# Early-fusion transformer block: softmax sums from the exponentials, normalisation with channels on partitions

**Profiler page.** One profiled execution on the slowest core, in us unless ns is written; L12 is line 12 of the kernel. 1 busy time (PEld: TensorE's weight loads), 2 busy tenths in 40 slices (PEclk: granted clock), 3 DMA queues, 4 the chain that ended last, 5 costly groups with the idle time before them and its releaser, 6 DMA issues. The chain is left out here.

```text
span 743.2 us, 12680 instructions
## 1 busy us (share of the span) xinstructions
PE 662.8 (89%) x4153; PEld 482.3 (65%) x4153; DVE 508.4 (68%) x1319; ACT 370.8 (50%) x839; POOL 295.4 (40%) x249
## 2 busy tenths in 40 slices
PE   7799999998999998999996689899899985888785
PEld 5578888886566698999994556566566562444343
DVE  0678888887551225444215779999999999975986
ACT  0366676775311112222212666866866864724774
POOL 0011111110016103211211059889888886850526
PEclk9999999999999999999998899999999998998999
DMA  9900000000316137678624202202202202000003
GB/s 255 348 9 1 0 0 0 0 1 26 104 52 215 31 89 283 209 237 273 219 105 115 100 2 101 100 2 101 100 0 101 100 1 100 1 0 1 0 2 99
DMA packets 21007, 64.80 MB, mean 87 GB/s; under 512 B 4287, under 2 KB 12643, under 8 KB 16995
## 3 DMA queue, kind: packets, MB, share of 16 engines
q1 hardware_dynamic: 18851, 58.48, 23.3%
q0 software_dynamic: 2112, 5.77, 2.5%
HBM read 57.53 MB, written 6.70 MB: 86 GB/s over the span
## 5 line engine op out<-in xcount | busy, mean ns | idle before, releaser
L1368 DVE TENSOR_TENSOR_SCAN arena<-ps,arena 128x452 f32<-128x452 f32 x128 | 133.7, 1087 | 7.0 <-ACT ps L833 2.2
L531 POOL TENSOR_TENSOR arena<-arena 128x904 f32<-128x904 f32 x64 | 124.5, 1946 | 32.9 <-DVE arena L1368 28.6
L833 ACT ACTIVATE ps<-arena,sh_w 128x448 f32<-128x448 f32 x128 | 78.9, 631 | 57.5 <-DVE arena L1368 57.2
L1694 PE MATMUL ps<-work,arena 128*128 128x128 f32 x704 | 82.7, 276 | 2.5 <-DMA arena<-in_ex_w 2.5
L606 ACT ACTIVATE work<-ps,work 113x113 f32<-113x113 f32 x256 | 68.4, 395 | 31.0 <-DVE work L975 31.0
L1694 PEld LDWEIGHTS ps<-work,arena 128*128 128x128 f32 x704 | 80.9, 192 | 3.3 <-ACT work L680 2.8
L1358 DVE TENSOR_TENSOR arena<-arena,ps 128x904 f32<-128x904 f32 x64 | 69.0, 1079 | 10.2 <-PE ps L1867 10.1
L975 DVE CUSTOM_DVE_ANT_0 ps<-ps,const 113x113 f32<-113x113 f32 x256 | 60.5, 315 | 14.4 <-PE ps L1493 14.4
L470 POOL TENSOR_TENSOR xT<-work 128x452 f32<-128x452 f32 x16 | 15.1, 942 | 136.1 <-DVE work L961 136.1
L577 POOL DMA_INDIRECT answers_e<-work,slot_token x22 | 21.5, 979 | 116.3 <-DVE work L1145 116.0
L1885 PE MATMUL ps<-arena,const 128*128 128x452 f32 x96 | 43.5, 576 | 13.0 <-POOL arena L531 13.0
(11 more groups left out here) (269 smaller groups left out, 1350.0 us busy)
## 6 DMA issues: line engine op xcount, KB each, us to landing
arena<-in_ex_w SPq DMA_DIRECT2D x22, 1024.0 KB, 5.4
arena<-c_rows SPq DMA_DIRECT2D x8, 1808.0 KB, 6.5
arena<-in_ex_w SPq DMA_DIRECT2D x8, 512.0 KB, 7.6
rows_in<-xn SPq DMA_DIRECT2D x4, 448.0 KB
xn<-answers_e SPq DMA_DIRECT2D x4, 448.0 KB
out<-resid SPq DMA_DIRECT2D x8, 224.0 KB
arena<-in_patches SPq DMA_DIRECT2D x3, 576.0 KB, 6.1
sh_w<-in_sh_w SPq DMA_DIRECT2D x1, 1536.0 KB, 12.0
```

Source lines behind the costliest of these rows:

```text
L531: pool.tensor_tensor(read[kp], state[kp], c_all[par][:, 2 * c:2 * c + 2, :].unsqueeze(2).broadcast_to([P, 2, KT, N]), ALU.mult)\
L833: act.activation(decay_ps(n)[:, :, 1:], delta[par].rearrange("p k (b s) -> p (k b) s", b=GB)[:, :, 1:], ACT.Exp, scale=a_neg[:, 2 * c + n: ...
L1368: dve.tensor_tensor_scan(state[kp][:, n].rearrange("p k s -> p (k s)"), decay_ps(n).rearrange("p q s -> p (q s)"), drive[kp][:, n].rearran ...
L1694: last = pe.matmul(ps[:, bank, m * ETILE:(m + 1) * ETILE], held, xgT[par][:, k, :], start=k == 0, stop=k == KT - 1, skip_group_check=True)
```

**Timings so far.**

| | before |
|---|---|
| median of 3 runs, us | 745.44 (745.21 to 750.64) |
| the profiled execution's own time, us | 745.19 |
| its span in the trace, us | 743.2 |
| TensorE busy | 662.8 us, 89% |
| VectorE busy | 508.4 us, 68% |
| ScalarE busy | 370.8 us, 50% |
| GpSimd busy | 295.4 us, 40% |

**Reference program.**

```python
def _L0_attn_ref(x, qkv_w, qkv_b, out_w, out_b):
    ...
    qkv = (x @ qkv_w + qkv_b).reshape(b, s, 3, h, hd)
    q, k, v = (qkv[:, :, 0], qkv[:, :, 1], qkv[:, :, 2])
    logits = jnp.einsum('bqhd,bkhd->bhqk', q, k)
    logits = jnp.where(causal_mask, -jnp.inf, logits) * scale
    att = jax.nn.softmax(logits, axis=-1)
    out = jnp.einsum('bhqk,bkhd->bqhd', att, v).reshape(b, s, d)
    return out @ out_w + out_b
...
h = jnp.concatenate([tokenized images, txt], axis=1)
h = h + _L0_attn_ref(_layernorm(h), ...)
h = h + _L0_ffn_ref(_layernorm(h), ...)
h = h + _L1_attn_ref(_layernorm(h), ...)
h = h + _L1_ffn_ref(_layernorm(h), ...)
```

**Patch.** Each exponential of ScalarE also gives its row sum (`accum_out`). VectorE takes the reciprocals of the 16 sums, read sixteen times each, so that it writes 113 x 256 of them (function `sums`, at the beginning of the next step, ahead of the maxima). TensorE turns these in two transposes, ScalarE copies them (128 x 226), and VectorE multiplies them onto the heads' outputs straight from PSUM (`weigh`), which gives the operand of the projection. The ScalarE copy of the outputs, the four transposes that put tokens on partitions, the two that turned the result back and its ScalarE copy are gone. The values are padded with zeros instead of ones and laid out so that two heads add into one block of 32 PSUM partitions; the number of these products stays 16.

```diff
@@ -184,13 +184,14 @@
         xT = pl.take((KT, S))
         qkT = pl.take((2 * KT, S))
         negmax = pl.take((HEADS,), S)
-        vh = [pl.take((HEADS, 32), S) for _ in range(2)]
+        vh = [pl.take((HEADS // 2, 3, HD), S) for _ in range(2)]
+        vh_rows = [half.rearrange("p m t e -> p m (t e)") for half in vh]
         probs = pl.take((QUADS, 4, S), S)
         probsT = pl.take((QUADS, 4, S), S)
-        attn = pl.take((QUADS, S))
-        rsum = pl.take((HEADS, 1), S)
-        attn_n = pl.take((D,), S)
-        attn_nT = pl.take((KT, S))
+        expsum = pl.take((HEADS,), S)
+        rsum = pl.take((HEADS, HD), S)
+        rsumT = pl.take((KT, S))
+        attn = pl.take((KT, S))
 
         sh_w = sb("sh_w", [P, EW])
         xn2_all = sb("xn2", [P, B, D])
@@ -345,8 +346,7 @@
         qk_ps, qk_ready, v_ps, v_ready = sem("qk_ps"), sem("qk_ready"), sem("v_ps"), sem("v_ready")
         score_ps, negmax_ready = sem("score_ps"), sem("negmax_ready")
         probsT_ps, probs_ready, av_ps = sem("probsT_ps"), sem("probs_ready"), sem("av_ps")
-        attn_copied, attnT_ps, rsum_ready, attn_ready = sem("attn_copied"), sem("attnT_ps"), sem("rsum_ready"), sem("attn_ready")
-        attn_nT_ps, attn_nT_ready = sem("attn_nT_ps"), sem("attn_nT_ready")
+        rsum_ready, rsumT_ps, rsumT_ready, attn_ready = sem("rsum_ready"), sem("rsumT_ps"), sem("rsumT_ready"), sem("attn_ready")
         oproj_ps, resid1_ready, bias_added = sem("oproj_ps"), sem("resid1_ready"), sem("bias_added")
         kz_ready, turned_dve, turned_act = sem("kz_ready"), sem("turned_dve"), sem("turned_act")
         out_done, rows_out = sem("out_done"), sem("rows_out")
@@ -551,7 +551,7 @@
             pool.memset(round_at[:, 1:2], -ROUND).then_inc(pool_set, 1)
             pool.memset(ones2[:, :], 1.0).then_inc(pool_set, 1)
             for half in vh:
-                pool.memset(half, 1.0).then_inc(pool_set, 1)
+                pool.memset(half, 0.0).then_inc(pool_set, 1)
 
             pool_attention(pool)
 
@@ -603,34 +603,29 @@
                 act.wait_ge(negmax_ready, QUADS * b + r + 1)
                 for j in range(4):
                     h = 4 * r + j
-                    last = act.activation(probs[:, r, j], ps[0:S, 3 + r, j * S:(j + 1) * S], ACT.Exp, scale=-1.0, bias=negmax[:, h:h + 1])
+                    last = act.activation(probs[:, r, j], ps[0:S, 3 + r, j * S:(j + 1) * S], ACT.Exp, scale=-1.0, bias=negmax[:, h:h + 1],
+                                          accum_out=expsum[:, h:h + 1])
                 last.then_inc(probs_ready, 1)
 
             def turn_probs(b, r):
                 act.wait_ge(probsT_ps, QUADS * b + r + 1)
                 act.activation(probsT[:, r], ps[0:S, 3 + r, 0:4 * S].rearrange("p (j s) -> p j s", j=4), ACT.Copy).then_inc(turned_act, 1)
 
-            def outputs(b):
-                act.wait_ge(av_ps, b + 1)
-                act.activation(attn, ps[:, 7, 0:QUADS * S].rearrange("p (r s) -> p r s", r=QUADS), ACT.Copy).then_inc(attn_copied, 1)
-
-            def turn_back(b):
-                act.wait_ge(attn_nT_ps, b + 1)
-                act.activation(attn_nT, ps[:, 2, 0:KT * S].rearrange("p (k s) -> p k s", k=KT), ACT.Copy).then_inc(attn_nT_ready, 1)
-
-            def step(b, back=True, more=True):
+            def sums(b):
+                act.wait_ge(rsumT_ps, b + 1)
+                act.activation(rsumT, ps[:, 7, D:D + KT * S].rearrange("p (k s) -> p k s", k=KT), ACT.Copy).then_inc(rsumT_ready, 1)
+
+            def step(b, more=True, back=True):
                 exps(b, 0)
                 if more:
                     turn_x(b + 1)
                 exps(b, 1)
                 if back:
-                    outputs(b - 1)
+                    sums(b - 1)
                 for r in range(2, QUADS):
                     exps(b, r)
                 for r in (2, 3):
                     turn_probs(b, r)
-                if back:
-                    turn_back(b - 1)
 
             act.wait_ge(attn_in, ATTN_LOADS * 16)
             turn_x(0)
@@ -638,11 +633,10 @@
             with act.Fori(0, B - 2) as i:
                 step(i + 1)
             step(B - 1, more=False)
-            outputs(B - 1)
+            sums(B - 1)
             act_rstd(act, 1, BUT_ONE_SEQS, load=False)
             for b in range(BEFORE_BACK):
                 turn_row(act, b)
-            turn_back(B - 1)
 
         def act_tokens(act):
             for pair in range(B // 2):
@@ -963,8 +957,8 @@
 
             def values(b, par):
                 dve.wait_ge(v_ps, b + 1)
-                dve.tensor_tensor(vh[par][:, :, 0:HD], ps[0:S, 0, 0:D].rearrange("p (h e) -> p h e", h=HEADS),
-                                  v_b.rearrange("p (h e) -> p h e", h=HEADS), ALU.add).then_inc(v_ready, 1)
+                dve.tensor_tensor(vh[par][:, :, 0:3:2, :], ps[0:S, 0, 0:D].rearrange("p (m t e) -> p m t e", t=2, e=HD),
+                                  v_b.rearrange("p (m t e) -> p m t e", t=2, e=HD), ALU.add).then_inc(v_ready, 1)
 
             def maxima(b):
 
@@ -980,14 +974,15 @@
                 dve.wait_ge(probsT_ps, QUADS * b + r + 1)
                 dve.tensor_copy(probsT[:, r], ps[0:S, 3 + r, 0:4 * S].rearrange("p (j s) -> p j s", j=4)).then_inc(turned_dve, 1)
 
+            def sums(b):
+                dve.wait_ge(probs_ready, QUADS * (b + 1))
+                dve.wait_ge(rsumT_ps, b)
+                dve.reciprocal(rsum, expsum.unsqueeze(2).broadcast_to([S, HEADS, HD])).then_inc(rsum_ready, 1)
+
             def weigh(b):
-
-                dve.wait_ge(attnT_ps, b + 1)
-                heads = ps[0:S, 2, :].rearrange("p (h e) -> p h e", h=HEADS)
-                dve.reciprocal(rsum, heads[:, :, HD:HD + 1]).then_inc(rsum_ready, 1)
-                dve.wait_ge(rsum_ready, b + 1)
-                dve.tensor_tensor(attn_n.rearrange("p (h e) -> p h e", h=HEADS), heads[:, :, 0:HD],
-                                  rsum.broadcast_to([S, HEADS, HD]), ALU.mult).then_inc(attn_ready, 1)
+                dve.wait_ge(av_ps, b + 1)
+                dve.wait_ge(rsumT_ready, b + 1)
+                dve.tensor_tensor(attn, ps[:, 7, 0:KT * S].rearrange("p (k s) -> p k s", k=KT), rsumT, ALU.mult).then_inc(attn_ready, 1)
 
             def add_resid(b):
                 dve.wait_ge(oproj_ps, b + 1)
@@ -999,6 +994,8 @@
             def step(b, par, first=False, last=False, answer=True):
                 if not last:
                     normalise(b + 1)
+                if not first:
+                    sums(b - 1)
                 maxima(b)
                 if answer:
                     add_resid(b - 2)
@@ -1505,53 +1503,47 @@
                 pe.wait_ge(v_ready, b + 1)
                 pe.wait_ge(turned_dve, 2 * b + 2)
                 pe.wait_ge(turned_act, 2 * b + 2)
-                for r in range(QUADS):
-                    for j in range(4):
-                        c = slice(32 * j, 32 * j + 32)
-                        last = pe.matmul(ps[c, 7, r * S:(r + 1) * S], vh[par][:, 4 * r + j, :], probsT[:, r, j, :],
-                                         start=True, stop=True, tile_position=(0, 32 * j), skip_group_check=True)
+                for k in range(KT):
+                    for t in range(2):
+                        for c in range(4):
+                            h = 8 * k + 2 * c + t
+                            last = pe.matmul(ps[32 * c:32 * c + 32, 7, k * S:(k + 1) * S], vh_rows[par][:, h // 2, HD * t:HD * t + 32],
+                                             probsT[:, h // 4, h % 4, :], start=t == 0, stop=t == 1, tile_position=(0, 32 * c),
+                                             skip_group_check=True)
                 last.then_inc(av_ps, 1)
 
-            def turn_heads(b, first=False):
-                pe.wait_ge(attn_copied, b + 1)
+            def turn_sums(b):
+                pe.wait_ge(rsum_ready, b + 1)
+                flat = rsum.rearrange("p h e -> p (h e)")
+                for k in range(KT):
+                    last = pe.transpose(ps[:, 7, D + k * S:D + (k + 1) * S], flat[:, k * P:(k + 1) * P], ident[0:S, 0:S])
+                last.then_inc(rsumT_ps, 1)
+
+            def project(b, first=False):
+                pe.wait_ge(attn_ready, b + 1)
                 if not first:
                     pe.wait_ge(resid1_ready, b)
-                for r in range(QUADS):
-                    last = pe.transpose(ps[0:S, 2, r * P:(r + 1) * P], attn[:, r, :], ident)
-                last.then_inc(attnT_ps, 1)
-
-            def turn_back(b):
-                pe.wait_ge(attn_ready, b + 1)
                 for k in range(KT):
-                    last = pe.transpose(ps[:, 2, k * S:(k + 1) * S], attn_n[:, k * P:(k + 1) * P], ident[0:S, 0:S])
-                last.then_inc(attn_nT_ps, 1)
-
-            def project(b):
-                pe.wait_ge(attn_nT_ready, b + 1)
-                for k in range(KT):
```

(22 more changed lines are left out.)

**Outcome.** The edit cost 2.2% of the run time.

| | before | after |
|---|---|---|
| median, us | 747.83 (745.21 to 750.64, 4 runs) | 764.25 (763.62 to 764.59, 4 runs) |
| ratio | | 1.0218, 95% interval 1.0168 to 1.0268 |
| the profiled execution's own time, us | 745.19 | 764.27 |
| its span in the trace, us | 743.2 | 762.3 |
| TensorE / VectorE / ScalarE busy, us | 662.8 / 508.4 / 370.8 | 675.6 / 529.0 / 384.0 |

A forecast was written before the change was run, and what follows sets the result against it. The prediction took the attention's ring of dependent engines as the bound: 0.5 + 1.1 - 0.4 = 1.2 us a step, 15 steps, 18 us, less about 1.5 us for the tail, giving 762 us, range 747 to 784 us.

The forecast's parts named there:

- The attention is a ring: Attention: scores, maxima, exponentials and turned copies release one another in turn; one turn takes 9.06 us, fifteen follow one another.
- The accumulator read, taken as 0.07 us each, 1.1 us a step: ScalarE's exponentials: each of 16 carries a read, taken between nothing and 0.14 us; nearly all 1.1 us in the ring.
- The wide reciprocal, 1.6 us from the rows of 2 and 16 elements, 0.5 us a step: VectorE ahead of the maxima: 256 elements take about 1.6 us; after idle time and lighter weighing about 0.5 us remains.
- Both costs in series: From one step's maxima to the next's: reciprocal 0.5 us and reads 1.1 us stand in series and are summed.
- A credit of 0.4 us a step: Attention step: removed transposes and copies, mostly beside the ring, credited as saving 0.4 us a step.
- A shorter end of the attention, 1.5 us given back: After the last attention step: the shorter tail gives back about 1.5 us.
- 18 were forecast: Attention's 15 steps: a net loss of 1.2 us a step makes 18 us.

**Why the prediction hit the time, and where its steps were off.**

The kernel became slower, 764.25 us after 747.83 us, mainly because each of the 256 exponentials of the attention now ends with a read of ScalarE's accumulator. The read's row is 254 ns long; it overlaps, and what it adds shows in the distance from one exponential to the next, 0.33 us instead of 0.24. Twelve or all sixteen of a step's reads lie on the way from one step's maxima to the next one's, depending on which way is the longer. Leaving out the reads alone brings the changed kernel to 750.84 us; putting them alone into the kernel before brings that one from 747.28 to 757.42 us. The wide reciprocal is the smaller cause: made a copy, it leaves 760.87 us, and added alone to the kernel before it makes 750.83 us of 747.28.

Point by point. An average step is taken over all fifteen of the attention; a middle step is the mean of twelve, without the first two and the last, as the first step is a case of its own (9.55 us before, 11.87 after).

- **The attention is a ring, and what lies on it counts in every step.** Right. The step grew by 0.79 us on average, 11.8 us in all, out of 14.4 us at the end of the attention and 19.1 us between the two profiled executions; 2.3 of the 11.8 us fell in the first step alone, and a middle step grew by 0.66 us (8.96 to 9.62). TensorE has fewer instructions than before (4089 matrix products after 4153) and that did not decide the time.
- **The accumulator read, taken as 0.07 us each, 1.1 us a step.** The mechanism was right. The size of one was too small (0.09 us from start to start) and that of sixteen too large: in a middle step they cost 0.81 us where the reciprocal is a copy, 0.59 beside the reciprocal and 0.57 in the kernel before. Sixteen times 0.09 would be 1.44 us; with the reciprocal a copy, 0.63 us of that ran in time in which ScalarE had waited for TensorE, which leaves the 0.81.
- **The wide reciprocal, 1.6 us from the rows of 2 and 16 elements, 0.5 us a step.** The duration was nearly right, 1.75 us. Per element it is (1746 - 166) / 254 = 6.2 ns, where the copy of the same 256 elements took 285 ns in all. The Trainium skill, "VectorE: DVE Perf Modes", section "First, the fixed hardware budget", says that the reciprocal goes through an iterated divide with a repeat count of 8; these rows show no more than its cost for an element, and that fits. A middle step it lengthened by 0.07 us beside the reads, 0.29 without them and 0.26 in the kernel before, where 0.5 was forecast. In the kernel before it filled not only the 0.92 us in which VectorE waited for the scores, which the forecast counted, but also 0.48 us of waiting for the products of queries and keys later in the step. On average over fifteen steps the three figures are 0.20, 0.43 and 0.27 us, as the first step adds about 2 us in the changed kernel (9.92 us with the copy, 11.87 with the reciprocal).
- **Both costs in series, so that they add: this step failed.** The forecast of 0.5 + 1.1 = 1.6 us a step is 1.00 us on average by measurement and 0.88 in a middle step, less than the two measured alone (0.80 + 0.43, in a middle step 0.81 + 0.29). There are two rings of nearly the same length. One goes from the maxima through twelve exponentials, the turn of the third quad, the values and the reciprocal back to the maxima on VectorE; it carries the reciprocal. The other goes through all sixteen exponentials, ScalarE's copy of the last quad and the scores; it carries every read and not the reciprocal. Taking the reciprocal away only uncovers the second one, 0.07 us shorter (9.55 us after 9.62).
- **A credit of 0.4 us a step for the fewer transposes and copies.** Right in sign, twice too large. With reads and reciprocal both left out the step is 0.21 us shorter than before, and the kernel takes 743.72 us against 747.99, a ratio of 0.9931 (0.9897 to 0.9964).
- **A shorter end of the attention, 1.5 us given back: wrong in sign.** With both costs left out the end is indeed 1.6 us shorter (12.8 us after 14.4). In the changed kernel it is 3.0 us longer. The forecast gave the end neither of the two costs. By the ends of the kernels the reciprocal, which stands ahead of the layer norm (1.74 us), makes 1.4 us (12.8 without both, 14.2 with it alone), the reads 1.3 (15.5 with both at full clock) and the low clock 1.9. TensorE, waiting 0.69 and 0.94 us for exponentials that are slower now, fell to half clock: the granted clock was 0.51 over the next 10 us. With eight plain products in those gaps it stayed at 1.00 and the end took 15.5 us instead of 17.4, in one trace of each kernel; the medians, 763.22 and 764.25 us, do not set them apart. The Trainium skill, "TensorE: Matmul & The Clock Gate", Part 1, says that a monitor of recent activity sets this clock; the trace agrees, 0.51 behind the waits and 1.00 with them filled.

So 762 us came close to the truth by luck: errors cancelled. From 745.44 us, the median of the kernel before at that time, the forecast added 16.5 us, and the medians then differed by 16.4. But the steps lost 11.8 us where 18 were forecast, and the end lost 3.0 us where 1.5 were to come back.

In the profiled executions, 19.1 us apart, 14.4 us are behind at the shared layer: 11.8 + 3.0, less 0.4 us by which the changed kernel came earlier to its first maxima. The other 4.7 us are not settled. The code behind is unchanged, and the stretch from there to the end of the trace took 555.3 us before and 560.0 in the changed kernel. It took 562.7 us with both costs left out, in an execution of 747.89 us where that kernel's median is 743.72. The granted clock goes with it: in the last 22 us of the changed kernel it was 0.74, in the last 23 us of the kernel before 0.95. The same is seen between executions of one kernel: of 19 of the kernel before the shortest (744.63 us) had a mean granted clock of 0.969 and the longest (755.80 us) one of 0.949. Why the clock falls in one execution and not in the next is not shown, and single traces can differ by this much.

**What to carry to other kernels.**

An accumulator output that looks free is one more instruction on the engine. Price it by the distance from start to start of the main instruction, and count how many lie on the ring that sets the step. Where several rings are nearly equal, removing one cost can give little, and removing two gives more than their sum: here 3.4 us for the wide reciprocal, 13.4 us for the reads and 20.5 us for both, by the medians. Look at the first step and the end apart from the steps between them: an average over all of them hid that the reciprocal cost 0.07 us in a middle step of the changed kernel. Repeating a reciprocal sixteen times to have it in the right shape costs sixteen divisions; reciprocate first and repeat by a copy (285 ns for the 256 elements here, while 16 reciprocals took 248 ns); that order was not tried.

**What the runs showed of the hardware.**

ScalarE's accumulator read has a row of 190 to 310 ns but adds about 0.09 us from one 113-element exponential to the next (0.33 us after 0.24). VectorE's reciprocal costs 6.2 ns an element (166 ns for 2, 1746 ns for 256). Two waits of 0.69 and 0.94 us close together in TensorE's list, each followed by a short group, were followed by ten microseconds at half clock (0.51), in the changed kernel. In the first step of the attention the clock was low in the kernel before too (0.60 from 38 to 42 us; 0.50 in the changed kernel). Over the end of the attention, in one trace of each kernel, the granted clock was 0.70, 0.73 and 0.79 in the three kernels with reads and no filling products, and 1.00 in the four without reads and in the one with filling products.
